# The record pass stores its one-hots of order B and layer 3's emission loads them

## What was changed

The record pass gets a ring of 8 one-hot buffers in place of 2, a store of each one-hot (128 KB) to a new DRAM tensor, and one more wait on VectorE (for the store that last used the buffer). Layer 3's emission no longer calls `emit`: SyncE loads the one-hots, TensorE does the 4 reading matmuls of a chunk, ScalarE copies the result out of PSUM and issues the store of the rows itself. VectorE has no part in it. The emission of layer 1 stays as it was.

```diff
--- before.py
+++ after.py
@@ -90,6 +90,7 @@
         edges_a = dram("edges_a", (GX, TPC * REC))
         s_src_rows = dram("s_src_rows", (GX, TPC * SW))
         dst_one_hots = dram("dst_one_hots", (CHX, P, CE), BF16)
+        src_one_hots = dram("src_one_hots", (CHX, P, CE), BF16)
         flow_src = dram("flow_src", (GX, TPC * 2 * FH))
         flow_back = dram("flow_back", (GX, TPC * HW))
         spline_msgs = dram("spline_msgs", (GX, TPC * D))
@@ -613,12 +614,12 @@
             ge = sbuf(ctx, "ge_b", [NB + 1, 2, P], BF16)
             idx = sbuf(ctx, "idx_sb", [P, DEEP, 1], I32)
             rec = sbuf(ctx, "rec_sb", [P, DEEP, TPC, REC])
-            onT = sbuf(ctx, "onT_sb2", [P, 2, CE], BF16)
+            onT = sbuf(ctx, "onT_sb2", [P, DEEP, CE], BF16)
             rows = sbuf(ctx, "rows_sb", [P, DEEP, TPC, SW])
             ps_x = [psum(ctx, f"ps_shift_b{k}", 512) for k in range(2)]
             ps_i = [psum(ctx, f"ps_i_sb{k}", 512) for k in range(2)]
             ps_r = [psum(ctx, f"ps_r_sb{k}", 512) for k in range(2)]
-            rec_in, kept = sems(ctx, "b_rec", DEEP), sems(ctx, "b_kept", DEEP)
+            rec_in, kept, on_kept = (sems(ctx, n, DEEP) for n in ("b_rec", "b_kept", "b_onkept"))
             names = ("b_ge", "b_shift", "b_idx", "b_idxk", "b_rel", "b_spread", "b_onT", "b_read", "b_rows", "b_tick")
             ge_ok, shift_ok, idx_ok, idx_kept, rel_ok, spread_ok, onT_ok, read_ok, rows_ok, tick = (sem(ctx, n) for n in names)
             dest = s_src_rows.rearrange("(c p) w -> c p w", p=P)
@@ -627,14 +628,20 @@
                 def _(sp):
                     for r in range(DEEP):
                         sp.sem_inc(kept[r], 16)
+                        sp.sem_inc(on_kept[r], 16)
+
+                    def store_one_hots(c, u, r):
+                        sp.wait_ge(onT_ok, c + 3)
+                        sp.dma_start(src_one_hots[c], onT[:, r, :]).then_inc(on_kept[r], 16)
 
                     def store(c, u, r):
                         sp.wait_ge(rows_ok, c + 3)
                         sp.dma_start(dest[c], rows[:, r].rearrange("p j w -> p (j w)")).then_inc(kept[r], 16)
 
-                    staggered(sp, (0, store), chunks=CHX, ring=DEEP)
+                    staggered(sp, (0, store_one_hots), (2, store), chunks=CHX, ring=DEEP)
                     for r in range(DEEP):
                         sp.wait_ge(kept[r], 16 * (CHX // DEEP + 1))
+                        sp.wait_ge(on_kept[r], 16 * (CHX // DEEP + 1))
 
                 @block.gpsimd
                 def _(pool):
@@ -689,7 +696,7 @@
                         b = block_of(pe, r, 1)
                         for j in range(TPC):
                             for k in range(3):
-                                last = pe.matmul(ps_r[r % 2][:, j * SW:(j + 1) * SW], onT[:, r % 2, j * P:(j + 1) * P],
+                                last = pe.matmul(ps_r[r % 2][:, j * SW:(j + 1) * SW], onT[:, r, j * P:(j + 1) * P],
                                                  S_parts[:, bass.ds(b, 1), k, :].rearrange("p o f -> p (o f)"),
                                                  start=k == 0, stop=k == 2)
                         last.then_inc(read_ok, 1)
@@ -720,7 +727,9 @@
                         dve.wait_ge(spread_ok, c + 1)
                         went_on(dve, dve_went_on)
                         dve.wait_ge(read_ok, c + 1)
-                        by_node(onT[:, r % 2, :], ps_i[r % 2][:]).then_inc(onT_ok, 1)
+                        went_on(dve, dve_went_on)
+                        dve.wait_ge(on_kept[r], came(u, 1, DEEP))
+                        by_node(onT[:, r, :], ps_i[r % 2][:]).then_inc(onT_ok, 1)
 
                     staggered(dve, (0, compare), (1, index), (6, by_nodes), chunks=CHX, ring=DEEP)
         clear_semaphores()
@@ -1887,7 +1896,59 @@
 
         layer3 = top.enter_context(ExitStack())
         neighbours = sbuf(layer3, "neighbours", [P, NB, 3 * D])
-        emit("xs", X_parts, 3 * D, BF16, x3_src, False, False)
+        with ExitStack() as ctx:
+            onT = sbuf(ctx, "onT_xs", [P, DEEP, CE], BF16)
+            rows = sbuf(ctx, "rows_xs", [P, DEEP, TPC, 3 * D], BF16)
+            ps_x = [psum(ctx, f"ps_x_xs{k}", 512) for k in range(2)]
+            onT_in, kept = sems(ctx, "xs_in", DEEP), sems(ctx, "xs_kept", DEEP)
+            read_ok, rows_ok = sem(ctx, "xs_read"), sem(ctx, "xs_rows")
+            dest = x3_src.rearrange("(c p) w -> c p w", p=P)
+            with nc.Block() as block:
+                @block.sync
+                def _(sp):
+                    def load(c, u, r):
+                        if reused(c, DEEP):
+                            sp.wait_ge(read_ok, c - DEEP + 1)
+                            went_on(sp, sp_went_on)
+                        sp.dma_start(onT[:, r, :], src_one_hots[c]).then_inc(onT_in[r], 16)
+
+                    staggered(sp, (0, load), chunks=CHX, ring=DEEP)
+
+                @block.tensor
+                def _(pe):
+                    def read(c, u, r):
+                        load_blocks(pe, blk_b, c, r)
+                        pe.wait_ge(rows_ok, c + 1)
+                        pe.wait_ge(onT_in[r], came(u, 1, DEEP))
+                        b = block_of(pe, r)
+                        for j in range(TPC):
+                            last = pe.matmul(ps_x[r % 2][:, j * 3 * D:(j + 1) * 3 * D], onT[:, r, j * P:(j + 1) * P],
+                                             X_parts[:, bass.ds(b, 1), :, :].rearrange("p o k f -> p (o k f)"),
+                                             start=True, stop=True)
+                        last.then_inc(read_ok, 1)
+
+                    staggered(pe, (0, read), chunks=CHX, ring=DEEP)
+
+                @block.scalar
+                def _(act):
+                    for r in range(DEEP):
+                        act.sem_inc(kept[r], 16)
+
+                    def keep(c, u, r):
+                        act.wait_ge(read_ok, c + 1)
+                        act.wait_ge(kept[r], came(u, 1, DEEP))
+                        act.copy(rows[:, r], ps_x[r % 2][:, 0:TPC * 3 * D].rearrange("p (j w) -> p j w", j=TPC)
+                                 ).then_inc(rows_ok, 1)
+
+                    def store(c, u, r):
+                        act.wait_ge(rows_ok, c + 3)
+                        act.dma_start(dest[c], rows[:, r].rearrange("p j w -> p (j w)")).then_inc(kept[r], 16)
+
+                    act.sem_inc(rows_ok, 2)
+                    staggered(act, (1, store), (0, keep), chunks=CHX, ring=DEEP)
+                    for r in range(DEEP):
+                        act.wait_ge(kept[r], 16 * (CHX // DEEP + 1))
+        clear_semaphores()
         with ExitStack() as ctx:
             with nc.Block() as block:
                 @block.vector
```

## What the kernel has to compute

```python
def _L3_gnn_ref(x, W, b, edge_src, edge_dst):
    n = x.shape[0]
    msgs = x[edge_src]
    summed = jax.ops.segment_sum(msgs, edge_dst, num_segments=n)
    cnt = jax.ops.segment_sum(jnp.ones_like(edge_dst, dtype=x.dtype), edge_dst, num_segments=n)
    neigh_mean = summed / jnp.maximum(cnt, 1.0)[:, None]
    h = jnp.concatenate([x, neigh_mean], axis=1)
    return jax.nn.relu(h @ W + b)
...
x = _layernorm(x + _L0_gnn_ref(x, L0_gnn_attn_w, src, dst), axis=-1)
x = _layernorm(x + _L1_gnn_ref(x, edge_index, edge_attr_16, ...), axis=-1)
x = _layernorm(x + _L2_gnn_ref(x, edge_index, edge_attr_2, ...), axis=-1)
x = _layernorm(x + _L3_gnn_ref(x, L3_gnn_W, L3_gnn_b, src, dst), axis=-1)
```

## Baseline

| | before |
|---|---|
| time, median of 3 runs | 23324.85 us (23309.7 to 23332.37) |
| the profiled execution's own time | 23319.64 us |
| its span | 23317.9 us |
| TensorE matmul busy | 18866.5 us (81%) |
| TensorE weight load busy | 16079.9 us (69%) |
| VectorE busy | 15263.8 us (65%) |
| ScalarE busy | 6205.9 us (27%) |
| GpSimd busy | 10555.8 us (45%) |
| moved by DMA | 2162.98 MB, mean 93 GB/s |

### One profiled run, no edit

How to read it: one execution, slowest core, us unless ns; L and a number is a source line. 1 busy time by engine, 2 the same in 40 slices (tenths; PEclk the granted TensorE clock), 3 DMA queues, 4 the chain that set the end, 5 groups by cost and what they waited for, 6 DMA issues and landing times. The chain is left out here.

```text
span 23317.9 us, 674776 instructions
## 1 busy us (share of the span) xinstructions
PE 18866.5 (81%) x173936; PEld 16079.9 (69%) x173937; DVE 15263.8 (65%) x37526; ACT 6205.9 (27%) x21497; POOL 10555.8 (45%) x12591
## 2 busy tenths in 40 slices
PE   9888888778877779988899998778888887778533
PEld 9777777756667767767677776668888885555322
DVE  7666666655578888865555556646666666656665
ACT  0111111122235532224433331113333331124211
POOL 0677777744444456610033336722222227720375
PEclk9555555555579999989999999979999999965555
DMA  2011111022244454444477774322222221122223
GB/s 114 24 26 26 26 26 26 24 62 64 64 104 133 133 123 125 126 105 183 183 228 228 228 225 119 102 49 68 68 68 68 68 68 47 49 49 83 75 70 57
DMA packets 2158237, 2162.98 MB, mean 93 GB/s; under 512 B 365594, under 2 KB 1863514, under 8 KB 2150490
## 3 DMA queue, kind: packets, MB, share of 16 engines
q1 hardware_dynamic: 1634906, 1330.94, 18.5%
q0 software_dynamic: 387328, 769.26, 14.3%
q10 hardware_dynamic: 135936, 61.93, 0.9%
HBM read 1330.55 MB, written 830.18 MB: 93 GB/s over the span
## 5 line engine op out<-in xcount | busy, mean ns | idle before, releaser
L447 POOL DMA_INDIRECT edges_a<-rec_s,slot x3136 | 3048.1, 972 | 1576.0 <-issue 1537.2
L1400 POOL DMA_INDIRECT rows<-flow_src,idx x944 | 891.5, 944 | 3095.3 <-ACT idx L1410 3076.8
L1733 PE MATMUL ps_v<-w_lo,U_lo 128*128 128x160 f32 x7552 | 1741.6, 312 | 573.6 <-ACT U_hi L1712 573.6
L499 PE MATMUL ps_l<-places,onT_s 98*128 98x98 f32 x6272 | 1927.3, 452 | 0.0
L1237 POOL DMA_INDIRECT rows_xd<-x_src,idx_xd x944 | 1007.1, 1067 | 1626.4 <-ACT idx_xd L1247 1415.2
L499 PEld LDWEIGHTS ps_l<-places,onT_s 98*128 98x128 f32 x6272 | 1718.3, 335 | 33.2 <-issue 0.2
L1733 PEld LDWEIGHTS ps_v<-w_lo,U_lo 128*128 128x128 f32 x7552 | 1204.5, 190 | 670.1 <-ACT U_hi L1712 670.1
L1735 PE MATMUL ps_v<-w_hi,U_hi 128*128 128x160 f32 x7552 | 1643.2, 299 | 0.0
L1781 DVE TENSOR_TENSOR U<-hat,ps_g 128x512 f32<-128x512 f32 x944 | 648.7, 687 | 1213.0 <-PE ps_g L1757 1210.9
L818 PE MATMUL ps_s_sa<-ident,rows_sa 128*128 128x128 f32 x7552 | 1137.5, 296 | 375.2 <-DVE s_max L869 301.4
L646 POOL DMA_INDIRECT rec_sb<-edges_a,idx_sb x944 | 889.5, 942 | 1112.4 <-ACT src_rel L660 728.9
(11 more groups left out here) (281 smaller groups left out, 50455.7 us busy)
## 6 DMA issues: line engine op xcount, KB each, us to landing
flow_src<-rows_fs SPq DMA_DIRECT2D x944, 256.0 KB
onT<-dst_one_hots SPq DMA_DIRECT2D x1888, 128.0 KB
flow_back<-H SPq DMA_DIRECT2D x944, 130.0 KB
dst_one_hots<-onT_sa SPq DMA_DIRECT2D x944, 128.0 KB
onT_e<-dst_one_hots SPq DMA_DIRECT2D x944, 128.0 KB
rec<-edges_a SPq DMA_DIRECT2D x1888, 64.0 KB
x_src<-rows_xs SPq DMA_DIRECT2D x944, 96.0 KB
s_src_rows<-rows_sb SPq DMA_DIRECT2D x944, 66.0 KB
```

The source lines that it names most:

```text
L447: pool.indirect_dma_start(rows_a, bass.IndirectOffsetOnAxis(ap=slot[:, r, j:j + 1], axis=0), rec[:, r, j, :], None).then_inc(scattered[r], 16)
L499: pe.matmul(ps_l[r % 2][:, j * NB:(j + 1) * NB], onT[:, r % RING, j * P:(j + 1) * P], before, start=True, stop=False)
L1400: pool.indirect_dma_start(rows[:, r, :], None, flow_src, bass.IndirectOffsetOnAxis(ap=idx[:, r, :], axis=0)).then_inc(rows_in[r], 16)
L1733: pe.matmul(o, U_lo[:, r % 2, j * P:(j + 1) * P], w_lo[:].rearrange("k a o -> k (a o)"), start=True, stop=False)
```

## Forecast, written ahead of the run

Transfers were taken to hold layer 3's new emission at 0.85 us a chunk, TensorE to pace the record pass. 313 us saved less 38 us paid gives 275 us less: 23,050 us, range 22,950 to 23,190 us.

## Timing with the edit

New time over old: 0.9956, so close to no change.

The changed kernel takes 23216.43 us (median, 23210.97 to 23228.4) against 23319.03 us before (23309.7 to 23332.37) in the same five rounds: ratio 0.9956, 95% interval 0.9941 to 0.997. It is faster by 103 us, 0.44%. The profiled execution has a span of 23214.7 us against 23317.9, also 103 us less.

A forecast was written before the change was run, and what follows sets the result against it.

The forecast's parts named there:

- The emission's compare and spread go, and the read and the copy stay as they are: Layer 3's emission: compare, spread (0.64 us of TensorE a chunk) and hand-overs go; read 0.50 us and copy 0.478 us remain.
- ScalarE adds 0.15 to 0.25 us to its copy: Layer 3's emission: ScalarE sees its copy end and issues the store, estimated 0.15 to 0.25 us, so 0.65 to 0.73 us.
- The transfers come in next, at 0.72 us or more: Layer 3's emission: 229 KB a chunk at about 319 GB/s need at least 0.72 us; 0.85 us taken, queues seldom being full.
- The emission gives 313 us: Layer 3's emission: 944 chunks in 802 us instead of 1115 us, 313 us less.
- The record pass pays 38 us: Record pass: one more VectorE wait, estimated 0.06 us, shows as 0.04 us a chunk, 38 us over 944; the store hides.
- The strongest way to a slower kernel: Record pass grows 425 us, transfers hold the emission at 1.0 us a chunk (171 us gained): 23,580 us; slower given 0.04.

The follow-up runs named there:

- the record side alone: Changed kernel's record pass storing its one-hots, with layer 3's emission building its own again as in the kernel before: 23349.94 us, ratio 1.0005 to the kernel before.

## Review

### Why the prediction was wrong

The forecast was 275 us less, 23,050 us; the kernel took 103 us less, 23216.43 us. The main cause of the outcome is that ScalarE, which was given the issue of the store, paces the new emission at 1.07 us a chunk (1.08 on average). It starts a copy (0.478 us), waits for that copy to end before it issues its store (0.16 us), issues it (0.338 us), and only then goes on to the next copy (0.09 us), none of it side by side. With the order changed by one chunk, so that the store issued is that of the chunk before and nothing else differs, the emission took 728.1 us instead of 1020.8, and the kernel 22949.34 us, a ratio of 0.9838 to the kernel before where the change as made has 0.9956.

- **The emission's compare and spread go, and the read and the copy stay as they are.** Right. VectorE's work fell to nothing, the read stayed at 0.50 us a chunk (466.3 us over 933) and the copy at 478 ns.
- **ScalarE adds 0.15 to 0.25 us to its copy, for 0.65 to 0.73 us a round.** This is the step that failed. The addition measured 0.59 us (0.16, 0.338 and 0.09), the round 1.07 us. No row behind that estimate had the length of an issue, though the trace of the kernel before had it, 332 ns for the store of the same rows from SyncE (the row below this list); and it was not asked whether the issue runs beside a copy, which the order of the code decides. It does not when the store belongs to the copy just started; with the store held back by one chunk more it does, and the copies stand 0.66 us apart, near the low end of the estimate, though not as a copy with something added: 0.22 us from the copy's start to the issue, 0.35 of issue, 0.09 to the next copy.
- **The transfers come in next, at 0.72 us or more, for a round of 0.85 us.** That step failed with it: they do not set the pace of the changed kernel. With more than half of the bytes left out, the emission took 1021.2 us, as long as with all of them, at a DMA share of 0.28 for 0.74. In the faster order the share is 0.96 at 298 GB/s, 0.77 us a chunk; leaving out the loads there brought 43 us. So the full-share rate read from the old emission (about 319 GB/s) was nearly right (298 over 0.96 is 310), and the 0.85 us, taken on the ground that queues are seldom full, was above the 0.77 us measured at a share of 0.96.
- **The emission gives 313 us.** It gave 93.9 us: 1114.7 to 1020.8. That is 219 us short. The whole miss is smaller, 172 us, because the record pass cost 31.5 us less than forecast and the rest of the kernel, where nothing was forecast, took some 16 us less (5 ahead of the emission, the record pass apart, and 10 behind it).
- **The record pass pays 38 us, from 0.06 us for one more wait.** No row had that 0.06 us. The pass paid 6.5 us by the traces (1965.8 to 1972.3 us; 1975.9 to 1978.5 us in five more kernels with the same pass), and with the record side alone the kernel measured 13 us over the one before, in an interval from 9 under to 35 over. TensorE's reads waited no longer than before (226.2 for 227.1 us ahead of them), so the one more wait on VectorE fell, as far as the traces show, into time that the pass had to spare.
- **The strongest way to a slower kernel was a record pass that grows by 425 us and an emission held by transfers.** The record half did not come. The emission was even slower than in that path (1.08 us a chunk where it had 1.0, and 94 us won where it had 171), but not for the cause named: what held it was the issuing engine.
```profile
L1160 SPq DMA_DIRECT2D x_src<-rows_xs x944: 332/332/602, 20736.6 to 21851.4; - x189
```

A further 10.4 us of the 103 came behind the emission, 7.7 of them in the gather pass, whose code is the same. From 1340.0 us before it went to 1332.3. In the other kernels, measured at other times and with the same code of that pass, it took 1331.7 us (two-chunk lag), 1334.7 (changed kernel without the loads), 1338.5 (lag, without the loads), 1339.5 (store issued by SyncE) and 1344.7 (the record side alone). Why it differs stays open; 7.7 us is within that spread.

### What to carry to other kernels

Moving a product from recomputation to memory frees the engines that made it, but the engine that issues the transfers can then set the pace: lay out that engine's round, with the measured length of an issue from the trace, before counting the bytes. A store issued by the engine that has just started the copy it depends on puts copy, wait and issue in series; hold it back by one more turn, so that it depends on a copy already done, and the issue runs beside the next copy (here 1.08 to 0.77 us a chunk). Handing the issue to another queue helps only if that queue has room for it: here SyncE already issued the loads, and with the stores as well the emission took 1135.3 us, more than the 1020.8 us with ScalarE's issue.

### What was not expected of the hardware

- An issue of a 96 KB or 128 KB transfer inside these loops takes 332 to 350 ns (medians) on SyncE and on ScalarE alike, and on SyncE with what the program does around it about 0.57 us: with one load and one store a chunk, and no wait of its own in the trace, SyncE took 1.14 us from load to load (1.20 on average), and the kernel was slower than before by 0.12%.
- ScalarE's queue can issue a transfer while its copy runs: the issue began 0.22 us after the start of a copy of 0.48 us, and ended 0.09 us after that copy's end. The copies then stood 0.66 us apart for 1.07.
- The record pass took a doubling of its traffic (64 to 126 GB/s, a share of 0.28 to 0.49) beside an indirect gather for each chunk, with 6.5 us in 1966 as the price in one pair of traces, and 13 us (9 less to 35 more) by the time of the kernel with the record side alone.
